# Quantiser way-back factors formed on VectorE instead of GpSimd, the root left unscaled, four instruction streams reordered

### Which function is being tuned?

```python
def rmsnorm(x):
    return x * jax.lax.rsqrt(jnp.mean(x * x, axis=-1, keepdims=True) + EPS)

def act_quant(x):
    scale = 127.0 / jnp.clip(jnp.max(jnp.abs(x), axis=-1, keepdims=True), 1e-05)
    q = jnp.clip(jnp.round(x * scale), -128.0, 127.0) / scale
    return x + jax.lax.stop_gradient(q - x)

def weight_quant(w):
    scale = 1.0 / jnp.clip(jnp.mean(jnp.abs(w)), 1e-05)
    q = jnp.clip(jnp.round(w * scale), -1.0, 1.0) / scale
    return w + jax.lax.stop_gradient(q - w)

def bitlinear(x, w, b):
    xq = act_quant(rmsnorm(x))
    wq = weight_quant(w)
    return jnp.einsum('bsd,fd->bsf', xq, wq) + b
...
# the layer: x = x + tanh(g_ffn[1]) * ffn(layernorm(x))
h = bitlinear(x, w1, b1)
h = jax.nn.gelu(h, approximate=False)
return bitlinear(h, w2, b2)
```

### Which lines change?

The factors `deq0` and `deq1` are formed on VectorE by one `scalar_tensor_tensor` on 128x2 for each group and layer, where GpSimd formed them by two `tensor_scalar` on 128x1. GpSimd no longer scales the first layer's root (`root4` to `tr0`): the constant moves into VectorE's maximum and into `vstep`, and VectorE gets one more small operation per group, `qf0`, which `d_t4` now waits for instead of the reciprocal. All four order lists are new. The count of filler pieces is as before (7 `w_pad` and 16 `w_end`, each a pair of matmuls); before the first weights' product (`s_center.0`) stand two of them instead of three, and before the first scores (`a_s.0`) four instead of five.

```diff
 PE_ORDER = (
-    "w_pad.0 w_pad.1 w_pad.2 s_center.0 k_kq.0 w_pad.3 w_pad.4 a_s.0 k_kq.1 w_pad.5 k_vv.0 k_kq.2 s_center1.0 a_pt0.0 "
+    "w_pad.0 w_pad.1 s_center.0 k_kq.0 w_pad.2 w_pad.3 a_s.0 k_kq.1 k_vv.0 w_pad.4 w_pad.5 k_kq.2 a_pt0.0 a_pt1.0 k_vv.1 "
...
 DVE_ORDER = (
-    "d_z1.7 d_scale1.6 d_amax1.7 d_t50.6 d_scale1.7 d_t50.7 d_res.6 d_res.7 ")
+    "d_z1.7 d_scale1.6 d_t50.6 d_amax1.7 d_scale1.7 d_t50.7 d_deq1.6 d_res.6 d_deq1.7 d_res.7 ")
...
 POOL_ORDER = (
-    "d_deq1.5 d_t4.7 d_x3b.6 d_deq0.7 d_pow5.6 d_t51.6 d_deq1.6 d_pow5.7 d_t51.7 d_x3b.7 d_deq1.7 ")
+    "d_xc.7 d_pow4.7 d_t4.7 d_x3b.7 d_pow5.6 d_t51.6 d_pow5.7 d_t51.7 ")
...
-                V.tensor_scalar(vstep[:, 0:1], vscale[:, 0:1], TINY / QMAX, None, ALU.mult)
+                dve.wait_ge(vinv_ready, 2)
+                V.tensor_scalar(vstep[:, 0:1], vscale[:, 0:1], 1.0 / (QMAX * RMS_ROOT), None, ALU.mult)
...
+            def top(n, g, ready):
+                now = {k: v[g % 2] for k, v in small.items()}
+                dve.wait_ge(top_ready[n], g + 1)
+                V.reciprocal(now[f"iv{n}"][:, :], now[f"tr{n}"][:, :]).then_inc(ready, 1)
...
             def d_scale0(g):
-                scale(0, g, amax0_ready, root0_ready)
+                dve.wait_ge(amax0_ready, g + 1)
+                dve.wait_ge(root_ready[4], g + 1)
+                behind(dve, deq_ready[0], g, 2)
+                tr = small["tr0"][g % 2]
+                V.scalar_tensor_tensor(tr[:, 0:T], tr[:, T:2 * T], TINY * RMS_ROOT, small["amax0"][g % 2][:, :], ALU.mult, ALU.max).then_inc(top_ready[0], 1)
+                top(0, g, inv_ready[0])
+                dve.wait_ge(inv_ready[0], g + 1)
+                V.tensor_scalar(small["qf0"][g % 2][:, :], small["iv0"][g % 2][:, 0:T], QMAX, None, ALU.mult).then_inc(qf0_ready, 1)
...
+            def dequant(n, g):
+                now = {k: v[g % 2] for k, v in small.items()}
+                dve.wait_ge(vstep_ready, 1)
+                dve.wait_ge(inv_ready[n], g + 1)
+                return V.scalar_tensor_tensor(now[f"deq{n}"][:, :], now[f"tr{n}"][:, 0:T], vstep[:, n:n + 1], now[f"iv{n}"][:, T:2 * T], ALU.mult, ALU.mult)
...
             def d_pow4(g):
                 pool.wait_ge(mv_ready[4], g + 1)
                 behind(pool, deq_ready[0], g, 2)
-                Q.tensor_tensor(root4[g % 2][:, :].unsqueeze(2), mv[4][g][:, :, 1:2], phalf[:, 0:T].unsqueeze(2), ALU.pow).then_inc(root_ready[4], 1)
-                pool.wait_ge(root_ready[4], g + 1)
-                Q.tensor_scalar(small["tr0"][g % 2][:, T:2 * T], root4[g % 2][:, :], RMS_ROOT * ROOT, None, ALU.mult).then_inc(root0_ready, 1)
+                Q.tensor_tensor(small["tr0"][g % 2][:, T:2 * T].unsqueeze(2), mv[4][g][:, :, 1:2], phalf[:, 0:T].unsqueeze(2), ALU.pow).then_inc(root_ready[4], 1)
...
             def d_t4(g):
-                pool.wait_ge(inv_ready[0], g + 1)
+                pool.wait_ge(qf0_ready, g + 1)
                 behind(pool, t4T_done, g, 2)
                 for t in range(T):
-                    m = Q.tensor_scalar(t4[g % 2][:, t, :], xc[g % 2][:, t, :], small["iv0"][g % 2][:, t:t + 1], RND16, ALU.mult, ALU.add)
+                    m = Q.tensor_scalar(t4[g % 2][:, t, :], xc[g % 2][:, t, :], small["qf0"][g % 2][:, t:t + 1], RND16, ALU.mult, ALU.add)
                 m.then_inc(t4_ready, 1)
-
-            def dequant(n, g):
-
-                now = {k: v[g % 2] for k, v in small.items()}
-                pool.wait_ge(vstep_ready, 1)
-                pool.wait_ge(inv_ready[n], g + 1)
-                for t in range(T):
-                    m = Q.tensor_scalar(now[f"deq{n}"][:, t:t + 1], now[f"tr{n}"][:, t:t + 1], now[f"iv{n}"][:, T + t:T + t + 1], vstep[:, n:n + 1],
-                                        ALU.mult, ALU.mult)
-                m.then_inc(deq_ready[n], 1)
```

More of the change, by code:

```diff
@@ L132, in build_program @@
         vtmp = sb("vtmp", [P, 2, F])
-        vsum, vscale, vinv, vstep = sb("vsum", [P, 2]), sb("vscale", [P, 2]), sb("vinv", [P, 2]), sb("vstep", [P, 2])
+        vsum, vscale, vinv, vstep = sb("vsum", [P, 2]), sb("vscale", [P, 2]), sb("vinv", [P, 2]), sb("vstep", [P, 3])
         v1q, v2q = sb("v1q", [P, F], BF16), sb("v2q", [P, FC, D], BF16)
@@ L171, in build_program @@
         xc, t4 = ring("xc", 2, [P, T, D]), ring("t4_", 2, [P, T, D], FP16)
-        small = {n: ring(n, 2, [P, T]) for n in ("amax0", "deq0", "amax1", "ms", "deq1")}
+        small = {n: ring(n, 2, [P, T]) for n in ("amax0", "qf0", "deq0", "amax1", "ms", "deq1")}
         small |= {n: ring(n, 2, [P, 2 * T]) for n in ("tr0", "iv0", "tr1", "iv1")}
-        root4 = ring("root4_", 2, [P, T])
         xqT = ring("xqT", 2, [P, GT], BF16)
@@ L221, in build_program @@
             "xc_ready amax0_ready t4_ready t4T_done xqT_ready up1_done z_ready h_ready ms_ready amax1_ready")
+        qf0_ready = sem("qf0_ready")
         top_ready, inv_ready, deq_ready = [[sem(f"{what}{n}") for n in range(2)] for what in ("top", "inv", "deq")]
-        root0_ready, root1_ready, t5T_done, hqT_ready, dn1_done, res_ready = sems(
-            "root0_ready root1_ready t5T_done hqT_ready dn1_done res_ready")
+        root1_ready, t5T_done, hqT_ready, dn1_done, res_ready = sems(
+            "root1_ready t5T_done hqT_ready dn1_done res_ready")
         block = stack.enter_context(nc.Block())
@@ L674, in d_amax0 @@
                 V.tensor_reduce(small["amax0"][g % 2][:, :], xc[g % 2][:, :, :], X, ALU.max, apply_absolute_value=True).then_inc(amax0_ready, 1)
-            def scale(n, g, amax_ready, rooted):
+            def top(n, g, ready):
                 now = {k: v[g % 2] for k, v in small.items()}
-                dve.wait_ge(amax_ready, g + 1)
-                dve.wait_ge(rooted, g + 1)
-                behind(dve, deq_ready[n], g, 2)
-                V.scalar_tensor_tensor(now[f"tr{n}"][:, 0:T], now[f"amax{n}"][:, :], 1.0 / QMAX, now[f"tr{n}"][:, T:2 * T],
-                                       ALU.mult, ALU.max).then_inc(top_ready[n], 1)
@@ L684, in scale @@
                 dve.wait_ge(top_ready[n], g + 1)
-                V.reciprocal(now[f"iv{n}"][:, :], now[f"tr{n}"][:, :]).then_inc(inv_ready[n], 1)
+                V.reciprocal(now[f"iv{n}"][:, :], now[f"tr{n}"][:, :]).then_inc(ready, 1)
             def d_scale0(g):
-                scale(0, g, amax0_ready, root0_ready)
+                dve.wait_ge(amax0_ready, g + 1)
+                dve.wait_ge(root_ready[4], g + 1)
+                behind(dve, deq_ready[0], g, 2)
+                tr = small["tr0"][g % 2]
@@ new lines, in d_scale0, with d_scale1 @@
+                V.scalar_tensor_tensor(tr[:, 0:T], tr[:, T:2 * T], TINY * RMS_ROOT, small["amax0"][g % 2][:, :], ALU.mult, ALU.max).then_inc(top_ready[0], 1)
+                top(0, g, inv_ready[0])
+                dve.wait_ge(inv_ready[0], g + 1)
+                V.tensor_scalar(small["qf0"][g % 2][:, :], small["iv0"][g % 2][:, 0:T], QMAX, None, ALU.mult).then_inc(qf0_ready, 1)
+            def d_scale1(g):
+                dve.wait_ge(amax1_ready, g + 1)
+                dve.wait_ge(root1_ready, g + 1)
+                behind(dve, deq_ready[1], g, 2)
+                tr = small["tr1"][g % 2]
+                V.scalar_tensor_tensor(tr[:, 0:T], small["amax1"][g % 2][:, :], 1.0 / QMAX, tr[:, T:2 * T], ALU.mult, ALU.max).then_inc(top_ready[1], 1)
+                top(1, g, inv_ready[1])
@@ new lines, in dequant, with d_deq0, d_deq1 @@
+            def dequant(n, g):
[3 more added lines that the diff above has]
+                return V.scalar_tensor_tensor(now[f"deq{n}"][:, :], now[f"tr{n}"][:, 0:T], vstep[:, n:n + 1], now[f"iv{n}"][:, T:2 * T], ALU.mult, ALU.mult)
+            def d_deq0(g):
+                dequant(0, g).then_inc(deq_ready[0], 1)
+            def d_deq1(g):
+                dequant(1, g).then_inc(deq_ready[1], 1)
@@ L708, in d_amax1 @@
                 m.then_inc(amax1_ready, 1)
-            def d_scale1(g):
-                scale(1, g, amax1_ready, root1_ready)
             def d_t50(g):
@@ L975, in d_t4 @@
             def d_t4(g):
-                pool.wait_ge(inv_ready[0], g + 1)
+                pool.wait_ge(qf0_ready, g + 1)
                 behind(pool, t4T_done, g, 2)
                 for t in range(T):
-                    m = Q.tensor_scalar(t4[g % 2][:, t, :], xc[g % 2][:, t, :], small["iv0"][g % 2][:, t:t + 1], RND16, ALU.mult, ALU.add)
+                    m = Q.tensor_scalar(t4[g % 2][:, t, :], xc[g % 2][:, t, :], small["qf0"][g % 2][:, t:t + 1], RND16, ALU.mult, ALU.add)
                 m.then_inc(t4_ready, 1)
-            def dequant(n, g):
-                now = {k: v[g % 2] for k, v in small.items()}
-                pool.wait_ge(vstep_ready, 1)
-                pool.wait_ge(inv_ready[n], g + 1)
-                for t in range(T):
-                    m = Q.tensor_scalar(now[f"deq{n}"][:, t:t + 1], now[f"tr{n}"][:, t:t + 1], now[f"iv{n}"][:, T + t:T + t + 1], vstep[:, n:n + 1],
-                                        ALU.mult, ALU.mult)
```

(5 more changed lines are left out.)

### What did one profiled run look like?

The page is one execution under the profiler, slowest core; times in us unless marked ns, Lnnn a source line. Parts: engine busy times, 40 slices in busy tenths (PEclk is TensorE's granted clock), DMA queues, the critical chain, the costliest instruction groups (busy, mean ns, idle before and its releaser), DMA issues.

```text
span 150.9 us, 4020 instructions
## 1 busy us (share of the span) xinstructions
PE 134.9 (89%) x1284; PEld 113.5 (75%) x1284; DVE 114.8 (76%) x390; ACT 107.0 (71%) x254; POOL 100.8 (67%) x200
## 2 busy tenths in 40 slices
PE   7899999999999999999999998999996795569952
PEld 6589588798978879879877986798894584458841
DVE  0127490694889969799889978998799699997943
ACT  0449958868269547999879989888896661727861
POOL 7203523637177489659969885979676999999682
PEclk9999999999999999999999999999999999999999
DMA  4999700000000000000010001000000010001102
GB/s 110 284 366 419 287 0 7 0 2 4 0 0 2 4 0 0 4 2 0 7 35 0 0 4 35 7 0 0 18 21 4 0 37 0 0 4 35 35 0 70
DMA packets 4627, 6.80 MB, mean 45 GB/s; under 512 B 768, under 2 KB 3200, under 8 KB 4608
## 3 DMA queue, kind: packets, MB, share of 16 engines
q1 hardware_dynamic: 3456, 5.57, 10.2%
q10 hardware_dynamic: 1152, 0.99, 2.2%
HBM read 5.51 MB, written 1.05 MB: 43 GB/s over the span
## 4 chain that ended last, share of the span: by engine, by line
PE 37%; POOL 27%; issue 16%; DVE 10%; ACT 5%; DMA 2%; POOLq 0%; DVEq 0%; ACTq 0%
PE bankB L275 12%; PE bankS L275 8%; POOL t_deq L988 6%; PE bankK L275 6%; PE bankC L275 4%; POOL t_t L979 4%; POOL t_rstd L924 4%; PE bankD L275 4%; POOL t_tr L948 3%; DMA t_watt<-in_watt 2%; POOL t_t L1001 2%; POOL t_x3b L1007 2%; POOL t_root L941 2%; DVE t_stats L509 2%; PE bankS L375 2%
## 5 line engine op out<-in xcount | busy, mean ns | idle before, releaser
L924 POOL TENSOR_TENSOR t_rstd<-t_mv,t_mhalf 128x2 f32<-128x2 f32 x32 | 22.5, 708 | 16.5 <-DVE t_mv L516 16.3
L509 DVE BATCH_NORM_STATS2 t_stats<-t_x 128x6 f32<-128x128 f32 x64 | 14.9, 278 | 7.2 <-DMA t_x<-in_x 5.3
L275 PE MATMUL bankB<-t_w,t_hT 128*128 128x128 f32 x128 | 17.0, 276 | 0.0
L275 PEld LDWEIGHTS bankB<-t_w,t_hT 128*128 128x128 f32 x128 | 16.0, 192 | 0.6 <-issue 0.2
L275 PE MATMUL bankB<-t_xnT,t_w 128*128 128x256 f32 x64 | 15.4, 384 | 0.0
L957 POOL TENSOR_TENSOR t_x<-t_att,t_x 128x256 f32<-128x256 f32 x8 | 5.8, 730 | 12.8 <-DVE t_att L600 12.7
L581 DVE TENSOR_REDUCE t_mx<-bankS 128x8 f32<-128x512 f32 x16 | 10.3, 684 | 5.3 <-PE bankS L275 5.2
L838 ACT ACTIVATE t_hT<-bankB,t_b 128x256 f32<-128x256 f32 x32 | 13.0, 473 | 1.0 <-PE bankB L275 0.9
L275 PEld LDWEIGHTS bankS<-t_vbd,t_probT 128*64 128x64 f32 x256 | 11.5, 137 | 2.7 <-issue 1.5
L275 PE MATMUL bankS<-t_vbd,t_probT 128*64 128x34 f32 x256 | 12.6, 227 | 0.3 <-ACT t_probT L735 0.3
L275 PEld LDWEIGHTS bankB<-t_xnT,t_w 128*128 128x128 f32 x64 | 11.6, 190 | 1.5
(11 more groups left out here) (130 smaller groups left out, 370.2 us busy)
## 6 DMA issues: line engine op xcount, KB each, us to landing
out<-t_res SPq DMA_DIRECT2D x8, 128.0 KB, 1.7
t_ctx<-in_ctxT SPq DMA_DIRECT2D x1, 640.0 KB, 8.4
t_xT<-in_xT SPq DMA_DIRECT2D x1, 640.0 KB, 9.4
t_x<-in_x SPq DMA_DIRECT2D x1, 640.0 KB, 10.8
t_w<-in_w SPq DMA_DIRECT2D x2, 256.0 KB, 7.3
t_rows<-in_rows ACTq DMA_DIRECT2D x1, 448.0 KB, 7.6
t_watt<-in_watt SPq DMA_DIRECT2D x2, 128.0 KB, 5.3
t_ctx<-in_ctxT SPq DMA_DIRECT2D x1, 256.0 KB, 5.7
```

Source lines behind the costliest of these rows:

```text
L275: return nc.tensor.matmul(out_, lhsT, rhs, start=start, stop=stop)
L509: m = V.bn_stats(stats[:, n, g % 2, t, 0:6], src[:, t, :])
L924: Q.tensor_tensor(rstd[n][g][:, :].unsqueeze(2), mv[n][g][:, :, 1:2], mhalf[:, 0:T].unsqueeze(2), ALU.pow).then_inc(root_ready[n], 1)
```

### How long did it take before?

| what | value |
|---|---|
| median of 3 runs | 153.22 us (153.0 to 154.46) |
| profiled execution: own time / span | 153.45 us / 150.9 us |
| TensorE busy (granted clock) | 134.9 us, 89% (1.0 throughout) |
| VectorE busy | 114.8 us, 76% |
| ScalarE busy | 107.0 us, 71% |
| GpSimd busy | 100.8 us, 67% |
| chain that ended last, by engine | PE 37%, POOL 27%, issue 16%, DVE 10%, ACT 5%, DMA 2% |

### What was predicted before the run?

VectorE and GpSimd together were taken to bound the stretch from about 110 us to the last store, TensorE mostly before it. Sum: 153.2 - 1.6 - 1.6 = 150.0 us, range 146.5 to 153.0.

### Did it help?

New time over old: 0.971, so faster.

The changed kernel took 149.43 us (median of 4 runs, 148.15 to 151.43) against 153.24 us for the kernel before, timed beside it. The ratio is 0.971, with a 95% interval of 0.962 to 0.980. The run of 151.43 us was in a slower state that some executions fall into; all ratios compare fast runs alone. The profiled execution took 149.34 us, its span is 147.5 us (before: 153.45 and 150.9).

A forecast was written before the change was run, and what follows sets the result against it.

The forecast's parts named there:

- What leaves GpSimd: GpSimd, mostly second half: 32 small products of 358 ns (11.1 us) and 8 scalings (1.8 us) go, 12.9 us.
- three of four: Work moved from GpSimd to VectorE: three of four microseconds taken from GpSimd simply vanish.
- What comes to VectorE: VectorE gets 16 products and 8 scalings on 128x2, 24 at 175 ns, 4.2 us.
- The nearest row: Profile row from which the prediction took 175 ns for each new small VectorE operation.
- How the gain passes through VectorE: 110 to 140 us: VectorE has 3.0 us idle, 1.4 us of new work lands there, leaving room for 1.6.
- Where the gain lies: 1.6 us gained in the stretch from 110 us, as much again in the 60 us ahead of it.
- the tail: Last group: 0.22 us scaling and 0.66 us products leave GpSimd's queue, new operation takes 0.2 back; nothing more counted.
- The first term: The 60 us ahead of 110 us: 1.6 us gained, though TensorE bounds part of it.
- the second: Stretch from 110 us: 1.6 us gained, the room left on VectorE.
- The way to the slower side: VectorE already binds, its 4.2 us come in full, GpSimd's relief becomes waiting: about 156 us; slower 0.10.
- The start: Start waits for the first weights' DMA, so one filler piece fewer ahead of it should cost nothing.

### Why was the prediction right?

The time was forecast as 150.0 us, and the kernel took 149.43 (ratio 0.971). The main cause is the one that was forecast: GpSimd's queue was relieved of small products. With 32 idle products of the same shape put back on GpSimd, and nothing waiting for them, the changed kernel took 153.44 us, as long as the kernel before (ratio 0.997), and 152.92 us (ratio 0.997) with TensorE's clock held at 1.000 by extra filler matmuls, whose results nobody reads. The full gain also needed lists that fit the relief and a TensorE that keeps its clock, and the prediction named neither. The mechanism was right; that the total came within 0.6 us is partly luck, as two of its terms below were off in opposite directions.

- **What leaves GpSimd.** The prediction took 12.9 us off GpSimd: 32 products of 358 ns and 8 scalings. GpSimd's busy time fell from 100.8 to 88.0 us. This term was right. By the prediction's own terms (12.9 us taken, 4.2 given) two of three microseconds vanish, not three of four as it says; measured, 5.2 of the 12.8 us came back on VectorE.

- **What comes to VectorE.** It counted 24 small operations at 175 ns, 4.2 us. They took 3.8 us (16 of 242 ns on average) and 1.4 us (8 of 170 ns), and VectorE's busy time rose from 114.8 to 120.0 us: a term 1 us too small. The nearest row was of the same operation on the same shape, with a constant where the products read a column; the products spread from 176 to 649 ns, and no run shows why. The Trainium skill (Perfetto Trace Analysis, Optimizing Scalar/DVE Operations) warns that moving work between GpSimd and VectorE may not help, since the two share a read port. Here the change with all its parts gave 2.9%, and the move alone, with the clock held, 1.0%; the measurement decides.

- **How the gain passes through VectorE.** The sum let through as much as VectorE had idle time left after its own new work: 3.0 us of the last 30 less 1.4, so 1.6 us, and as much before. The idle time was the right place to look: between 50 and 140 us VectorE waited 5.6 us for GpSimd before and 0.7 after, and from 110 to 140 us it went from 27.0 to 29.3 us busy. But not all of that idle time was waiting for GpSimd (1.9 of the 3.0 us behind 110), and 2.3 us of the new work landed there, not 1.4. Nor does the trace show the new work as a cost: with all 16 products left out, the changed kernel took 149.24 us against 149.43. The intervals leave 1.7 us open, so taking 1.4 us off the room is neither supported nor ruled out.

- **Where the gain lies.** It was put half ahead of 110 us and half behind it, 1.6 us each. The marks of the traces show 1.1 us gained from the first to the last end of stage a, the softmax attention (17 to 108 us), 2.8 from there to the second layer's input of the last group, and 0.1 in the tail, the one stretch for which the prediction counted nothing more. The first term was 0.5 us too large and the second 1.3 too small, and the trace of the changed kernel began 0.6 us later besides. Up to 110 us TensorE was busy 105.95 us before and 106.59 after, so there it left little to gain.

- **Why the relief shortens the way.** Before, the products themselves made up 6% (about 9 us) of the chain of waits that ended last. What a queue that runs in order makes of them is shown by the 32 idle products: the inverse root of the first MLP's norm in group 6 then stands behind two pairs of them, starts 2.6 us after its mean and variance began instead of 1.25, and VectorE waits 0.84 us for it; all its waits for GpSimd grow from 0.7 to 4.6 us. In the kernel before the same root started 2.3 us after its mean and variance, but no product stood right ahead of it: the rounding there waited 0.82 us for a reciprocal of VectorE. And the one wait of VectorE for GpSimd from 108 to 127 us was for a product itself (1.0 us). So there the products were paid for both by those who read them (1.4 of 5.6 us between 50 and 140 us) and by those who stood behind them; how each came to its share was not followed step by step.

- **The way to the slower side.** It was put down to VectorE's 4.2 us in full, about 156 us (153.2 and 4.2 make 157.4). A version with the products moved and the lists of before did take 155.63 us (ratio 1.016), but for another reason: TensorE was busy 0.89 of the 2 us from 112 to 114 us, after which the granted clock fell from 1.00 to 0.50, and a product that took 1.95 us at full clock took 3.62 us. With 14 more filler pieces and the same move it took 151.75 us (ratio 0.990, 0.986 to 0.994). The clock was thus a risk of some 3.9 us that the prediction had not seen. 1.00 and 0.50 are 2.4 and 1.2 GHz, the two levels that the Trainium skill gives (TensorE: Matmul & The Clock Gate, The HAM clock gate); the trace agrees: a value between them, such as 0.72, stands only in windows that lie between those of the two.

- **What the lists do.** New lists without the move gave 0.998 (0.994 to 1.002). The move without them gave 0.990 with the clock held. Together they give 0.971. So about 1% is the move by itself, and some 2% more comes only when both are there. By the marks (one trace each), the move with the lists of before and the clock held gains as much up to the end of stage a (1.3 us; 1.1 in the changed kernel), but only 0.8 us up to the second layer's input (2.8), and its tail is 1.2 us longer, not 0.1 shorter: the lists matter behind some 107 us. That remainder was not split further: the changed kernel also leaves out the 1.8 us of root scaling and adds `qf0`, and the extra fillers of the run with the move alone may cost a little themselves. The new lists without the move were timed with one place for the products on GpSimd, and with a clock that fell to 0.50 for 2 us; holding it in the version with the idle products, which lost as much, gave back some 0.5 us (153.44 to 152.92), with the ratio unchanged.

- **The start.** One filler piece fewer ahead of the first weights was said to cost nothing. The second half of the first product of stage k starts at 6.27 us (6.25 before) and the first scores at 9.10 (8.86 before). The first output of stage a starts at 18.0 us (17.4 before), but with the same lists it also started at 16.9 and 17.2 us, so no cost shows beside the scatter of executions.

### What carries over to other kernels?

Price small work on an engine that runs in order by what stands behind it, and not only by its own reader: put idle operations of the same size in its place, and the time that comes back is the price. When work is moved off one engine, look at TensorE's granted clock in the new trace before judging the move, since a gap that opens in its stream can cost more than the move gives. And time the move and the reordering apart: here the lists alone gave nothing and the move alone, once the clock was held, a third of the 2.9% that they gave together.

### What was unexpected of the hardware?

The same VectorE copy (128x128, f32 to f16) took 216 to 218 ns in the three traces with the lists of before and 874 to 892 ns in the five with the new lists. With the new lists GpSimd ran a 128x128 `tensor_scalar` and then a fill beside it; with the lists of before, the end of a root on 128x2 and the start of a 128x256 sum. The copy's own operands are the same. No run was made to separate what runs beside it from its place in the list, so the cause stays open. Before and after:

```profile
L559 DVE CAST t_ident<-t_const x1: 217/217/217, 33.8 to 33.8; 128x128 f16<-128x128 f32 x1
L561 DVE CAST t_ident<-t_const x1: 879/879/879, 22.9 to 22.9; 128x128 f16<-128x128 f32 x1
```
